# Local attention on one core: VectorE's order in even steps, reciprocal and outputs ahead of sine products and sum of squares

## The edit

VectorE's chunk work is cut into two functions. The cosine product stays where the whole was; the two sine products and the sum of squares move into a callback that the step calls at its very end, behind the reciprocal and the normalised outputs. In odd steps, which have no reciprocal, the order stays as it was. The split of the next layer's projection weights moves to the callback too, and stands in odd steps only. The first attention passes a callback that does nothing.

```diff
-        def att_dve(dve, a, it, where, masks, scale, floor, before, beside, sink, spans, mine):
+        def att_dve(dve, a, it, where, masks, scale, floor, before, beside, behind, sink, spans, mine):
...
                     nc.vector.tensor_tensor(o_n[:, p % 2, :].rearrange("p (c d) -> p c d", d=HD), o[:, :, 0:HD],
                                             inv.broadcast_to([P, 4, HD]), ALU.mult).then_inc(a.o.sem, 1)
+                behind(i)
...
             def project(z, n, it):
-                if n not in QK:
-                    return
+                if n in QK:
+                    rotate_a(z, n, it)
+                    rotate_b(z, n, it)
+
+            def rotate_a(z, n, it):
                 hs, c, t = it * 2 + z, n, n % 2
                 kind, ps = c // 2, qk_raw[:, t, :]
                 dve.wait_ge(lp_act.sem, lp_act.after(hs, n + 1))
...
                     cos_s[:, kind, t, :].unsqueeze(1).broadcast_to([P, HC, HD]), ALU.mult)
+
+            def rotate_b(z, n, it):
+                hs, c, t = it * 2 + z, n, n % 2
+                kind, ps = c // 2, qk_raw[:, t, :]
                 for y in range(2):
                     last = nc.vector.tensor_tensor(
                         halves(r_b[:, t, :])[:, :, y, :], halves(ps)[:, :, 1 - y, :],
...
-                            if n is not None:
-                                project(z, n, it + ahead)
+                            if n in QK:
+                                rotate_a(z, n, it + ahead)
                         if place != "last" and i == X_AT:
                             shift_x(it + 2, e)
+
+                    def behind(i):
+
+                        s = i + e * LH
+                        for z, ahead, n, _ in events(i, not last):
+                            if n in QK:
+                                rotate_b(z, n, it + ahead)
                         if place == "end" and s in W_LO_AT:
                             split_qkv(l + 1, W_LO_AT.index(s))
```

More of the change, by code:

```diff
@@ L1122, in body @@
                     att_dve(dve, A, it, span(A, kind == "first", kind == "last"), (mask_w[:, 0:P], mask_w[:, P:384]),
-                            lambda t, h: -0.125, lambda h: sink_g[:, h:h + 1], side, nothing, True, A_SPANS, even)
+                            lambda t, h: -0.125, lambda h: sink_g[:, h:h + 1], side, nothing, nothing, True, A_SPANS, even)
                 all_groups(dve, first, last, body)
@@ L1256, in double @@
                             lambda t, h: q_neg[:, t, h:h + 1],
-                            lambda h: 3.0e38, nothing, side, False, B_SPANS,
+                            lambda h: 3.0e38, nothing, side, behind, False, B_SPANS,
                             lambda i: fi is not None and i + e * LH in F_RELIEF)
```

## The computation

```python
x = layernorm(x + windowed_attention_with_sinks(x))          # 64 heads, batch 8, 256 tokens, width 128
y = x
for i in range(6):                                           # DEPTH
    # local attention: 16 heads of 64, windows of 32, each query window sees the window before and its own
    q, k, v = split(shift_tokens(y) @ Wqkv[i])
    q, k = l2norm(q) * q_scale[i], l2norm(k) * k_scale[i]
    q = q * cos * scale + rotate_half(q) * sin * scale
    k = k * cos / scale + rotate_half(k) * sin / scale
    attn = softmax(where(mask, -big, 8 * q @ k.T))
    y = (attn @ v) @ Wo[i] + y
    # gated feed-forward
    a, gate = split(layernorm(shift_tokens(y)) @ W1[i] + b1[i])
    y = (a * gelu(gate)) @ W2[i] + b2[i] + y
x = layernorm(x + y)
```

## The kernel as it stood

| what | value |
|---|---|
| time, median of 3 runs | 3684.87 us (3680.76 to 3685.86) |
| profiled execution: its own time, its span | 3683.15 us, 3681.3 us |
| TensorE busy | 3410.3 us (93%) |
| ScalarE busy | 2714.9 us (74%) |
| VectorE busy | 2503.1 us (68%) |
| GpSimd busy | 1763.3 us (48%) |
| granted TensorE clock, mean | 0.983 of full speed |

### Its profile

The page is one execution under the profiler, slowest core; times in us unless marked ns, Lnnn a source line. Parts: engine busy times, 40 slices in busy tenths (PEclk is TensorE's granted clock), DMA queues, the critical chain, the costliest instruction groups (busy, mean ns, idle before and its releaser), DMA issues.

```text
span 3681.3 us, 93609 instructions
## 1 busy us (share of the span) xinstructions
PE 3410.3 (93%) x23496; PEld 2893.4 (79%) x23496; DVE 2503.1 (68%) x9367; ACT 2714.9 (74%) x6677; POOL 1763.3 (48%) x2082
## 2 busy tenths in 40 slices
PE   7999999999998799998999999999999999999996
PEld 5888888888887588877778877787787777877885
DVE  4666666666665677776777777776777767777775
ACT  5666666666676587777787777887777877778874
POOL 1000000000000676666766767666667667677662
PEclk9999999999999799999999999999999999999998
DMA  3010010000001000000000000000000000000000
GB/s 105 36 41 37 38 38 37 36 38 37 36 38 55 19 4 4 8 10 23 4 4 8 28 8 4 8 28 8 4 1 11 25 8 4 8 28 7 5 4 15
DMA packets 62376, 78.96 MB, mean 21 GB/s; under 512 B 30070, under 2 KB 41972, under 8 KB 60916
## 3 DMA queue, kind: packets, MB, share of 16 engines
q1 hardware_dynamic: 61940, 74.13, 5.9%
HBM read 24.85 MB, written 1.05 MB: 7 GB/s over the span
## 4 chain that ended last, share of the span: by engine, by line
PE 64%; DVE 12%; issue 11%; ACT 10%; ACTq 1%; POOL 1%; DMA 1%; DVEq 0%; SPq 0%; POOLq 0%
PE bank L1429 9%; PE bank L1402 9%; PE bank L1503 8%; PE bank L447 6%; PE bank L1486 6%; PE bank L1409 5%; PE bank L1313 4%; PE bank L1315 4%; PE bank L1314 4%; DVE turns L1172 3%; PE bank L1494 3%; PE bank L439 3%; ACT qk_raw L935 3%; DVE ssum L1177 2%; PE bank L1478 2%
## 5 line engine op out<-in xcount | busy, mean ns | idle before, releaser
L505 ACT ACTIVATE p_e<-s_m,row_min 128x128 f32<-128x128 f32 (+2 forms) x2560 | 953.8, 425 | 7.4 <-DVE row_min L463 2.9
L463 DVE CUSTOM_DVE_ANT_0 s_m<-bank,mask_l,q_neg 128x128 f32<-128x128 f32 (+1 forms) x1536 | 500.0, 362 | 390.2 <-PE bank L1486 359.6
L1503 PEld LDWEIGHTS bank<-v_both,p_t 128*128 128x128 f32 x4608 | 598.2, 192 | 211.4 <-issue 122.9
L521 ACT ACTIVATE p_t<-bank 128x256 f32<-128x256 f32 (+2 forms) x1024 | 463.5, 453 | 376.8 <-PE bank L1409 244.1
L1503 PE MATMUL bank<-v_both,p_t 128*128 128x65 f32 x4608 | 625.9, 272 | 119.1 <-DVE o_n L495 85.7
L771 POOL TENSOR_TENSOR rinv<-sfl,neg_half 128x8 f32<-128x8 f32 x384 | 676.0, 1760 | 0.0
L463 DVE CUSTOM_DVE_ANT_0 s_m<-bank,mask_w,sink_g 128x128 f32<-128x128 f32 (+1 forms) x1024 | 387.6, 415 | 398.4 <-PE bank L1402 397.2
L544 POOL TENSOR_TENSOR row_sink<-row_min,rows_b 128x4 f32<-128x4 f32 x256 | 51.3, 200 | 1075.4 <-DVE row_min L463 1075.4
L1486 PE MATMUL bank<-f_arena 128*128 128x256 f32 (+1 forms) x1536 | 512.6, 416 | 13.9 <-issue 13.4
L769 POOL TENSOR_TENSOR r_s<-turns 128x512 f32<-128x512 f32 x384 | 493.0, 1284 | 30.7
L1402 PE MATMUL bank<-turns 128*128 128x256 f32 (+1 forms) x1024 | 414.1, 486 | 0.2 <-issue 0.2
(11 more groups left out here) (153 smaller groups left out, 6948.1 us busy)
## 6 DMA issues: line engine op xcount, KB each, us to landing
w_stage<-wr_arena SPq DMA_DIRECT2D x40, 384.0 KB, 2.6
raw<-in_wqkv SPq DMA_DIRECT2D x7, 1536.0 KB, 6.1
w_stage<-wr_arena SPq DMA_DIRECT2D x40, 256.0 KB, 2.3
w_stage<-wg_arena SPq DMA_DIRECT2D x24, 384.0 KB, 2.6
w_stage<-wg_arena SPq DMA_DIRECT2D x24, 256.0 KB, 2.3
wo_l<-in_wo_l SPq DMA_DIRECT2D x12, 256.0 KB, 2.8
f_in<-x_cur SPq DMA_DIRECT2D x24, 128.0 KB
f_in<-x_cur SPq DMA_DIRECT2D x24, 127.0 KB
```

Of the source, the lines that this page charges most:

```text
L463: nc.vector.tensor_tensor_reduce(out=s_m[:, h % a.ring, e * w:(e + 1) * w], in0=bank[B_S[t]][:, e * w:(e + 1) * w], in1=mask, scale=scale( ...
L505: last = nc.scalar.activation(p_e[:, h % a.ring, o:o + w], s_m[:, h % a.ring, e * w:(e + 1) * w], ACT.Exp, bias=row_min[:, c:c + 1], scale ...
L521: nc.scalar.activation(p_t[:, t, 0:2 * (pad + w)].rearrange("p (e n) -> p e n", e=2)[:, :, 0:w], bank[B_T[t]][:, 0:2 * (pad + w)].rearrang ...
L1503: last = nc.tensor.matmul(o_ps(e, t), p_t[:, t, c:c + P], v_l[:, t - k, 2 * p + e, :], start=(k == 0), stop=(k == t))
```

## Forecast, written ahead of the run

TensorE, 93% busy, was taken to set the pace, waiting 85.0 us for normalised outputs. A little over half was to return: 85 x 0.56 = 48 us, so 3685 - 48 = 3637 us, range 3600 to 3684.

## Measured

Run time stayed within half a per cent, down by 0.47%.

The changed kernel takes 3665.69 us (median of 5, 3664.04 to 3667.20) against 3684.87 us: a ratio of 0.9953 with a 95% interval of 0.9939 to 0.9967. It is 19 us faster, where 48 us were forecast.

The account below looks back on a forecast made before the run.

Parts of the forecast that it names:

- no work is added and only the order changes: VectorE's even chunk steps: cosine product, reciprocal, outputs, then sine products and sum of squares; no work added or taken away.
- the wait of 85 us in 110 places is spread over all even chunk steps, 0.77 us each: TensorE's value matmuls of an even head wait for stored normalised outputs: 85.0 us in 110 waits, 0.77 us each.
- its count of chunks on the longest chain: Sine products' 3% of 3681 us, at 2 x 0.49 us a chunk, is about 112 chunks, fitting the 110 waits.
- a little over half of the removed wait returns: Of TensorE's 85 us wait for outputs, 85 x 0.56 = 48 us comes off the kernel's time.
- the outputs come earlier and the reciprocal need not wait for it: Even chunk steps: outputs come 1.43 us earlier; earlier value matmuls had ended by the cosine product, so the reciprocal should not wait.
- The way to a slower kernel that was named: VectorE limits chunk steps; 0.59 us delay reaches TensorE's turns through GpSimd, costing 28 us: 3713 us; slower 0.07.

## Review

### Why the prediction was wrong

The direction was right; the win was 19 us instead of 48 us. The main cause: the new order wins only in steps 10 and 12 and loses in steps 2 and 4. With the new order in steps 10 and 12 alone the kernel took 3646.75 us, 38 us less than before; in steps 2 and 4 alone it took 3709.47 us, 25 us more.

- **That no work is added and only the order changes** failed as a reckoning of time: the instructions are the same, but their lengths are not. An instruction's length depended on what GpSimd did beside it. In steps 2 to 4 the delayed sine products and sums of squares put VectorE's two-operand products beside GpSimd's 128x512 add: step 4's sine products went from 37 to 86 us over 45 batches, step 3's cosine products from 48 to 73 us. VectorE's busy time rose by 67 us, the outputs of step 6 came late, and step 7 of TensorE took 27.6 us more. With GpSimd's streaming operations replaced by powers of about the same length, step 7 took only 0.4 us more in the new order: the loss there hangs on the stretch and not on the mere delay of the sums.
- **That the wait of 85 us in 110 places is spread over all even chunk steps, 0.77 us each**, failed. Of 85.7 us in the whole trace of before, 65.8 us stand behind steps 10 and 12 (21.8 and 44.0 us), 11.4 us behind steps 2 and 4, and 8.5 us behind step 14, which the change does not touch. GpSimd's streaming made most of it, the key normalisation behind step 10 and mainly the add behind step 12: without streaming the kernel before waits 35 us in all. In steps 2 and 4 there was little to win. The forecast took its count of chunks on the longest chain, about 112 at 2 x 0.49 us, for a confirmation of the 110 waits. It was none: 18 of the 112 waits in the whole run stand behind step 14, which has no such chunk, and 0.49 us was itself a mean of sine products of 0.42 us alone and 1.5 us beside the add.
- **That a little over half of the removed wait returns** was right where the wait was: 38 us of 65.8 us, or 58%, with steps 10 and 12 alone. The share was a guess that no row gave, so its closeness is luck. What came back there was taken up where the forecast looked for it: step 12's projections (+17.9 us), which wait longer for ScalarE's copy, and the turns in steps 13 and 15 (+11.9 us each), which wait longer for ScalarE and for VectorE's gate. In step 5 the 19.4 us won were all but spent in step 6 (+17.2 us), with TensorE then waiting for ScalarE's turned probabilities.
- **That the outputs come earlier and the reciprocal need not wait for it** was right: the wait behind steps 2, 4, 10 and 12 is gone (none of the four has 1.5 us of it left), and the reciprocal's idle time for the value matmuls grew only from 14.1 to 27.2 us, nearly all of it in step 8, behind the late value matmuls of step 7.
- **The way to a slower kernel that was named**, a delay of 0.59 us going through GpSimd to the turns, was not what cost the time. GpSimd's wait for the sum of squares did grow, by 161 us, but in steps 2 to 8 the turns took only 4.7 us more, and some 25 of the 27.6 us lost in step 7 stand at its value matmuls. In step 13 a part of it may show: there the weight loads of the turns waited 23.6 us for GpSimd's query factors instead of 6.3 us, but the step as a whole took 44 us less.

A first explanation, that the stretch alone ate the missing 30 us everywhere, fell: with GpSimd's streaming operations replaced the change was worth 17.6 us, no more than with them, because most of the wait to be won had gone too.

What stays open: whether the new order in step 4 alone, or in only one of steps 10 and 12, would do better. None was tried.

### What to carry to other kernels

Put a wait down to the places in the loop where it stands before multiplying its mean by the number of places: the same reordering can win in one and lose in another, and here the better change was half of the change. When instructions are moved in time on VectorE, look what GpSimd streams in the place where they land; the length of a two-operand product read from the old place does not travel with it. Work moved off one engine's path shows up as lateness two or three steps later, so add up the change step by step and not by waits alone.

### What the runs showed of the hardware

VectorE's products of two operands in on-chip memory are held up by GpSimd's 128x512 add of two such operands, and the add is held up by them. In the batch shown the two sine products and the add start together at 1351.15; the add ends at 1352.70 (1.55 us instead of 1.28 us), the second product at 1352.98. In that trace, of the changed kernel, 122 sine products that met the add most took 1.04 us on average and those beside nothing 0.42 us; masks, which read one operand from the accumulation memory, took 0.36 to 0.37 us either way, and the sum of squares with its single operand 0.67 us.

The Trainium skill, "SBUF — State Buffer", section "Who interferes with whom", says that a VectorE instruction with two inputs in that memory contends with a GpSimd instruction that reads it, and that the pair of ports is an exclusive lock. This trace agrees for the add: the second product, 0.42 us alone, took 1.50 us and ended 0.28 us behind the add. By "Terms" of the same page of the Trainium skill the lock is held for the whole instruction; GpSimd's power of 128x8, which reads that memory too and lasted 1.8 us, did not show it: 269 sine products of the changed kernel that met it most took 0.417 us on average, as if alone. So what mattered in these runs was how long GpSimd streams, not how long it is busy.
